# Gram of four samples as one whole-array matmul, with its diagonal blocks copied out by two engines

### What is the reference?

```python
e = stack([tbl_f[ids[:, f]] for f in range(26)], axis=1)      # 2048 x 26 x 128
combined = concatenate([dense[:, None, :], e], axis=1)        # 2048 x 27 x 128
gram = einsum('bfd,bgd->bfg', combined, combined)             # 2048 x 27 x 27
z = concatenate([dense, gram[:, iu, ju]], axis=1)             # the 351 pairs above the diagonal
h = relu(concatenate([z, dense], axis=1) @ W_top1 + b_top1)   # 607 -> 512
h = relu(h @ W_top2 + b_top2)                                 # 512 -> 256
y = h @ W_top3                                                # 256 -> 1
```

### What was edited?

`embT` now has 32 columns for each sample, 27 vectors and 5 columns that VectorE sets to zero once, and the four samples of the four partition groups are neighbours. One matmul takes them together: 128 weight columns, 4 x 27 moving columns, 128 x 108 results in PSUM, of which the four diagonal blocks are wanted. A bank holds four such matmuls, so a Gram step is cut into four quarters that alternate between the two banks. After each quarter ScalarE copies the blocks of partition groups 0 and 1 to `gram`, VectorE those of groups 2 and 3, and TensorE waits for both before it writes the bank again. In `LAST` the steps "V" now stand ahead of the first "G", and the first "C" stands right behind its "G". The buffer `wd` shares memory with `h1`, so that its load waits for the earlier use of that buffer.

```diff
@@ -41,6 +41,7 @@
     GROUPS = [range(g, min(g + 4, NGV)) for g in range(0, NGV, 4)]
     NG = len(GROUPS)
     QB = 16
+    QG = 4
     NP = F * (F - 1) // 2
     ZC = 3
...
@@ -65,8 +66,8 @@
     FIRST = [("O", 0), ("G", (0, 0)), ("C", (0, 0)), ("W", 0), ("G", (0, 1)), ("C", (0, 1)), ("T", (1, 0)), ("O", 1),
              ("W", 1), ("T", (1, 1)), ("O", 2), ("W", 2), ("T", (1, 2)), ("O", 3), ("G", (1, 0)), ("C", (1, 0)), ("O", 4),
              ("W", 3), ("G", (1, 1)), ("C", (1, 1)), ("O", 5), ("D", 0), ("T", (0, 0)), ("O", 6), ("T", (0, 1)), ("O", 7)]
-    LAST = [("T", (0, 2)), ("V", 0), ("G", (0, 0)), ("V", 1), ("V", 2), ("C", (0, 0)), ("G", (0, 1)), ("Z", 0),
-            ("C", (0, 1)), ("T", (1, 0)), ("L1", 0), ("L1", 1), ("T", (1, 1)), ("D", 0), ("T", (1, 2)), ("L2", 0),
+    LAST = [("T", (0, 2)), ("V", 0), ("V", 1), ("V", 2), ("G", (0, 0)), ("C", (0, 0)), ("G", (0, 1)), ("C", (0, 1)),
+            ("Z", 0), ("T", (1, 0)), ("L1", 0), ("L1", 1), ("T", (1, 1)), ("D", 0), ("T", (1, 2)), ("L2", 0),
             ("G", (1, 0)), ("C", (1, 0)), ("L2", 1), ("G", (1, 1)), ("C", (1, 1)), ("L3", 0)]
     T_FIRST = [2, 5, 7]
...
@@ -103,7 +104,7 @@
         emb = [sb_(f"emb{s}", [P, NGV, D]) for s in range(2)]
 
 
-        embT = sb_("embT", [P, TILES, P * F + 32 - F])
+        embT = sb_("embT", [P, TILES, P * 32])
         hotT = sb_("hotT", [P, NX, N])
...
         y = sb_("y", [P, U * TILES])
         wz_hi = sb_("wz_hi", [ZP, ZC, H1], fp32r)
         wz_lo = sb_("wz_lo", [ZP, ZC, H1], fp32r)
-        wd = sb_("wd", [P, H1])
+        wd = h1[:, 0:2, :].rearrange("p m n -> p (m n)")
         wd_hi = sb_("wd_hi", [P, H1], fp32r)
         wd_lo = sb_("wd_lo", [P, H1], fp32r)
...
@@ -207,7 +207,8 @@
 
 
         TU = TILES * NG // 2
-        GU = TILES
+        GS = QB // QG
+        GU = TILES * 2 * GS // 2
         WU = NB // 2
 
...
@@ -270,6 +271,7 @@
                 elif k == NX + 2:
                     sp.dma_start(stage[s][:, :], w_top2.rearrange("(k p) n -> p k n", p=P)).then_inc(s_stage[s], 16)
                 else:
+                    sp.wait_ge(s_lo, NX + 3)
                     sp.dma_start(wd[:, :], w_top1[0:D, :]).then_inc(s_stage[s], 16)
                     sp.dma_start(stage[s][:, 0:H1], w_top1[D + NP:, :]).then_inc(s_stage[s], 16)
...
@@ -372,7 +373,7 @@
 
         def embT_of(f, n, t):
 
-            return embT[:, t, 0:P * F].rearrange("p (b f) -> p f b", f=F)[:, f:f + n, :]
+            return embT[:, t, :].rearrange("p (q j f) -> p f j q", j=J, f=32)[:, f:f + n, :, :]
 
 
...
@@ -389,6 +390,15 @@
                 lot = slice(i % 2 * R, i % 2 * R + R)
                 last = copy(pairs[:, :, OFF[f]:OFF[f] + F - 1 - f],
                             src[lot, i // 2 * P:(i // 2 + 1) * P].rearrange("p (j f) -> p j f", f=32)[:, :, f + 1:F])
+            return last
+
+        def copy_gram(copy, t, b, s, quads):
+
+            at = t * Q + b * QB + s * QG
+            for j in quads:
+                lot = slice(32 * j, 32 * j + 32)
+                last = copy(gram[lot, :, at:at + QG].rearrange("p f r -> p r f"),
+                            gp[s % 2][lot, 0:QG * J * F].rearrange("p (k j f) -> p k j f", j=J, f=F)[:, :, j, :])
             return last
 
         @block.vector
@@ -436,12 +446,21 @@
                 dve.wait_ge(op_free, (u + 1) * NX)
                 if before(u, -1):
                     dve.wait_ge(gp_full[1], u * GU)
+                else:
+                    for t in range(TILES):
+                        nc.vector.memset(embT[:, t, :].rearrange("p (b f) -> p b f", f=32)[:, :, F:], 0.0)
                 for t in range(TILES):
-                    nc.vector.tensor_copy(embT_of(NGV, NX, t), hotT[:, :, t * P:(t + 1) * P]).then_inc(hot_moved, 1)
+                    nc.vector.tensor_copy(embT_of(NGV, NX, t), hotT[:, :, t * P:(t + 1) * P].rearrange("p x (j q) -> p x j q", j=J)
+                                          ).then_inc(hot_moved, 1)
                 if not before(u, -1):
                     make_hot(1, 1)
                 for step, a in steps(u):
-                    if step == "D":
+                    if step == "C":
+                        t, b = a
+                        for s in range(GS):
+                            dve.wait_ge(gp_full[s % 2], u * GU + (t * 2 + b) * GS // 2 + s // 2 + 1)
+                            copy_gram(nc.vector.tensor_copy, t, b, s, (2, 3)).then_inc(gp_free[s % 2], 1)
+                    elif step == "D":
 
                         if before(u, -1):
...
@@ -544,7 +563,7 @@
                         copy(denseT[:, :, t * Q:(t + 1) * Q],
                              tp[b][:, 0:P].rearrange("p (j q) -> p j q", q=Q))
                     copy(embT_of(vectors[0], len(vectors), t),
-                         tp[b][:, 0:len(vectors) * P].rearrange("p (f b) -> p f b", b=P)
+                         tp[b][:, 0:len(vectors) * P].rearrange("p (f j q) -> p f j q", j=J, q=Q)
                          ).then_inc(tp_free[b], 1)
 
...
@@ -582,10 +601,9 @@
                             turned(u + 1, t, part)
                     elif step == "C":
                         t, b = a
-                        act.wait_ge(gp_full[b], u * GU + t + 1)
-                        at = t * Q + b * QB
-                        copy(gram[:, :, at:at + QB].rearrange("p f r -> p r f"),
-                             gp[b][:, 0:QB * F].rearrange("p (q f) -> p q f", f=F)).then_inc(gp_free[b], 1)
+                        for s in range(GS):
+                            act.wait_ge(gp_full[s % 2], u * GU + (t * 2 + b) * GS // 2 + s // 2 + 1)
+                            copy_gram(copy, t, b, s, (0, 1)).then_inc(gp_free[s % 2], 1)
                     elif step == "O":
                         if before(u, 1):
...
@@ -718,15 +735,16 @@
                             for i in range(2):
                                 pe.wait_ge(tp_free[i], u * TU + ((t + 1) * NG + 1 - i) // 2)
                             pe.wait_ge(hot_moved, u * TILES + t + 1)
-                        wait(pe, gp_free[b], u * GU + t)
-
-                        for q in range(QB):
-                            for j in range(J):
-                                at = (j * Q + b * QB + q) * F
-                                last = nc.tensor.matmul(gp[b][32 * j:32 * j + 32, q * F:(q + 1) * F],
-                                                        embT[:, t, at:at + 32], embT[:, t, at:at + F],
+                        for s in range(GS):
+                            n = (t * 2 + b) * GS // 2 + s // 2
+                            wait(pe, gp_free[s % 2], 2 * (u * GU + n))
+                            for k in range(QG):
+                                q = b * QB + s * QG + k
+                                four = embT[:, t, q * J * 32:(q + 1) * J * 32]
+                                last = nc.tensor.matmul(gp[s % 2][:, k * J * F:(k + 1) * J * F],
+                                                        four, four.rearrange("p (j f) -> p j f", f=32)[:, :, 0:F],
                                                         start=True, stop=True)
-                        last.then_inc(gp_full[b], 1)
+                            last.then_inc(gp_full[s % 2], 1)
                     elif step == "O":
                         if before(u, 1):
...
```

More of the change, by code:

```diff
@@ L131, in dlrm_tower_kernel @@
                  h2[:, :, :].rearrange("p m n -> p (m n)")]
-        assert VC * D <= M1 * N <= F * R and NX * N + VC * D <= P * F and H1 <= M2 * N
+        assert VC * D <= M1 * N <= F * R and NX * N + VC * D <= P * 32 and H1 <= M2 * N
         first_hot = embT[:, 1, 0:NX * N].rearrange("p (x n) -> p x n", n=N)
@@ L158, in dlrm_tower_kernel @@
         s_zero = sem("s_zero")
-        s_pad = sem("s_pad")
         s_rowi = sem("s_rowi")
@@ L319, in _ @@
             nc.gpsimd.iota(row_i[:, :], [[1, VC]], base=0, channel_multiplier=VC).then_inc(s_rowi, 1)
-            nc.gpsimd.memset(embT[:, :, P * F:], 0.0).then_inc(s_pad, 1)
             pool.wait_ge(s_zero, 1)
@@ L699, in _ @@
             pe.wait_ge(s_ident, 1)
-            pe.wait_ge(s_pad, 1)
             for k in range(NX):
@@ L745, in tower @@
                         for b in range(2):
-                            pe.wait_ge(gp_free[b], (u + 1) * GU)
+                            pe.wait_ge(gp_free[b], (u + 1) * 2 * GU)
                     for i in V_STEPS[a]:
@@ L821, in last_tower @@
                     pe.wait_ge(wp_free[b], (U - 1) * WU)
-                pe.wait_ge(gp_free[0], U * GU)
+                pe.wait_ge(gp_free[0], U * 2 * GU)
                 layer_1_dense(0)
                 layer_1_dense(2)
-                pe.wait_ge(gp_free[1], U * GU)
+                pe.wait_ge(gp_free[1], U * 2 * GU)
                 for i, vectors in enumerate(LAST_V):
```

### What did one profiled run look like?

One profiled execution on the slowest core, in us unless ns is written; L12 is line 12 of the kernel. 1 busy time (PEld: TensorE's weight loads), 2 busy tenths in 40 slices (PEclk: granted clock), 3 DMA queues, 4 the chain that ended last, 5 costly groups with the idle time before them and its releaser, 6 DMA issues.

```text
span 729.4 us, 14555 instructions
## 1 busy us (share of the span) xinstructions
PE 419.5 (58%) x6264; PEld 376.7 (52%) x6264; DVE 202.0 (28%) x219; ACT 243.7 (33%) x518; POOL 278.2 (38%) x297
## 2 busy tenths in 40 slices
PE   1645174462927639185481935729376392844887
PEld 1544062451917529184471935629265381844887
DVE  2455042160312504124040431404213061230213
ACT  1341061160603506044160531506133070420863
POOL 7617707235071441705326062350715417063000
PEclk9696575685867959577595875959668595675999
DMA  5452132021020210202111020210202102011000
GB/s 156 163 159 57 51 99 69 23 55 44 20 69 13 62 36 26 68 4 69 29 47 50 0 76 22 54 43 15 72 11 65 32 15 53 4 45 25 4 2 3
DMA packets 21271, 34.81 MB, mean 48 GB/s; under 512 B 8370, under 2 KB 10930, under 8 KB 21241
## 3 DMA queue, kind: packets, MB, share of 16 engines
q0 software_dynamic: 9216, 18.89, 10.3%
q1 hardware_dynamic: 11881, 15.46, 7.0%
q10 hardware_dynamic: 144, 0.01, 0.0%
HBM read 34.33 MB, written 0.01 MB: 47 GB/s over the span
## 4 chain that ended last, share of the span: by engine, by line
PE 49%; issue 38%; DMA 5%; ACT 5%; DVE 2%; SPq 1%; ACTq 0%; DVEq 0%
PE op L672 15%; PE gp L726 15%; PE wp L681 9%; DMA idx_hot<-in_ids_hot 5%; PE tp L696 4%; PE wp L767 2%; ACT pairs L507 2%; ACT embT L507 1%; PE wp L802 1%; SPq L264 1%; ACT hotT L507 1%; PE wp L672 1%; DVE pairs L390 0%; DVE hot L411 0%; DVE embT L440 0%
## 5 line engine op out<-in xcount | busy, mean ns | idle before, releaser
L350 POOL DMA_INDIRECT emb<-in_tbl,idx x288 | 277.2, 963 | 385.3 <-DMA idx<-in_ids 287.3
L726 PE MATMUL gp<-embT 128*32 128x27 f32 x4096 | 111.3, 209 | 261.2 <-issue 260.3
L726 PEld LDWEIGHTS gp<-embT 128*32 128x32 f32 x4096 | 81.1, 125 | 293.0 <-issue 290.5
L411 DVE TENSOR_TENSOR hot<-ip,row 125x2048 fp32r<-125x2048 f32 x56 | 127.8, 2289 | 244.3 <-PE op L672 186.2
L672 PE MATMUL op<-hot,tab_hi 125*128 125x256 f32 x480 | 138.9, 319 | 26.0 <-DVE tab_lo L422 14.0
L507 ACT ACTIVATE gram<-gp 128x432 f32<-128x432 f32 x32 | 30.2, 945 | 333.8 <-PE gp L726 333.8
L672 PE MATMUL op<-hot,tab_lo 125*128 125x256 f32 x480 | 133.4, 308 | 0.0
L672 PEld LDWEIGHTS op<-hot,tab_hi 125*128 125x128 f32 x480 | 105.3, 219 | 29.0 <-issue 25.3
L672 PEld LDWEIGHTS op<-hot,tab_lo 125*128 125x128 f32 x480 | 105.3, 219 | 0.7 <-issue 0.7
L507 ACT ACTIVATE embT<-tp 128x512 f32<-128x512 f32 (+1 forms) x80 | 87.0, 1192 | 0.7 <-PE tp L696 0.5
L475 DVE TENSOR_TENSOR pairs_lo<-wp,pairs_hi 117x512 fp32r<-117x512 f32 (+1 forms) x14 | 7.2, 552 | 146.4 <-ACT pairs_hi L507 146.4
(11 more groups left out here) (136 smaller groups left out, 442.1 us busy)
## 6 DMA issues: line engine op xcount, KB each, us to landing
idx_hot<-in_ids_hot SPq DMA_DIRECT2D x32, 256.0 KB
emb<-in_tbl,idx POOLq DMA_INDIRECT x288
emb<-in_dense SPq DMA_DIRECT2D x16, 64.0 KB
h<-in_tbl SPq DMA_DIRECT2D x2, 500.0 KB
gram<-in_tbl SPq DMA_DIRECT2D x2, 500.0 KB
embT<-in_tbl SPq DMA_DIRECT2D x2, 500.0 KB
emb<-in_tbl SPq DMA_DIRECT2D x2, 500.0 KB
h<-in_W_top SPq DMA_DIRECT2D x1, 512.0 KB
```

The source lines that it names most:

```text
L350: nc.gpsimd.indirect_dma_start(emb[t][:, f, :], None, tables[f - 1], bass.IndirectOffsetOnAxis(ap=idx[t][:, f - 1:f], axis=0),).then_inc(s ...
L411: nc.vector.tensor_tensor(hot[k % 2][:, :, :], indices.unsqueeze(1).broadcast_to([VP, VC, N]), row[0:VP, :].unsqueeze(2).broadcast_to([VP, ...
L726: last = nc.tensor.matmul(gp[b][32 * j:32 * j + 32, q * F:(q + 1) * F], embT[:, t, at:at + 32], embT[:, t, at:at + F], start=True, stop=True)
```

### How fast was the old version?

| | us |
|---|---|
| time, median of 3 runs | 426.25 (426.18 to 426.69) |
| span of the profiled execution | 729.4 |
| TensorE matmuls busy in the profile | 419.5 (58%) |
| GpSimd busy | 278.2 (38%) |
| ScalarE busy | 243.7 (33%) |
| VectorE busy | 202.0 (28%) |

### What did the forecast say?

TensorE and GpSimd were taken to bound the kernel closely; 70 us more matmul time and about 1 us more waiting a step, half or more hidden, plus a 4 to 5 us tail, gave plus 20 us: 446 us, 415 to 485.

### Did it help?

Change in run time: +26.3%.

The kernel after takes 537.68 us (median of 4 runs, 537.46 to 542.59), the kernel before beside it 426.47 us: a ratio of 1.263 (95% interval 1.257 to 1.269), 111.2 us more. The prediction had 446, in a range of 415 to 485.

What follows compares the result with a forecast made beforehand.

Steps and rivals of the forecast that it cites:

- the timed kernel is held by TensorE and GpSimd close together: Timed loop: TensorE and GpSimd bound it closely; gathers start 1.25 us apart, 45 us a unit, 360 of the 426 us.
- the idle time at issue is the profiler's: Gram's matmuls: nearly all of the profile's 261.2 us idle at issue is absent when timed; undisturbed, 32 steps take 41 us.
- The forecast's rival: Gram's issue idle time also in timed run, say 80 us: 80 go, 70 return partly hidden, about 405 us; faster 0.22.
- a wide record costs 0.11 us, 70 us in all more: Gram matmuls with 128 weight columns: about 0.11 us a record; a step becomes 3.5 us, plus 2.2, 70 us in all.
- half or more of the added time vanishes beside the gathers: Loop: half or more of TensorE's added time expected to hide beside GpSimd's gathers, as TensorE has some slack there.
- the tail pays 4 to 5 us: Tail of the kernel: expected to pay its added time in full, 4 to 5 us.
- TensorE may wait about 1 us more a step: Gram step: VectorE's 2.29 us comparison often precedes its copies and only two banks exist, so TensorE may wait about 1 us more.
- the copies become shorter, two of about 0.26 us for each engine and quarter: Gram copies out of PSUM: two of about 0.26 us for each engine and quarter, in place of 0.95 us.

### Why was the prediction right in direction and wrong in size?

Main cause. The loss comes from the new copies, and most of it from VectorE's copies standing behind a one-hot comparison of 2.29 us in VectorE's queue. With its copies moved ahead of that comparison, and nothing else changed, the kernel took 471.6 us in place of 537.7, 66 us less, and TensorE's wait for VectorE's copies fell from 61.2 to 13.6 us.

Against the 424.6 us that the kernel before took beside the experiments, the kernel after is 113 us longer (111 in its own comparison). With the wide matmuls and the old single copy by ScalarE, which leaves out the extraction of the diagonal blocks, the kernel took 439.2 us: 15 us for the wide matmuls, and 98 us for the copies on top. In the other order, with the small matmuls and the new copies, it took 543.0 us: 118 us for the copies, and 5 us less for the wide matmuls on top. So the shares don't add up to a fixed sum, but the copies carry nearly all of it either way.

By busy and idle time of TensorE, in profiles whose spans fit the timed runs (idle is the span less the busy time):

| kernel | span | TensorE busy | idle |
|---|---|---|---|
| before, second profile | 422.4 | 343.1 | 79.3 |
| wide matmuls, one copy | 436.6 | 389.5 | 47.1 |
| wide matmuls, new copies, copies ahead of the comparison | 469.6 | 401.1 | 68.5 |
| after | 535.8 | 425.5 | 110.3 |
| small matmuls, new copies | 542.8 | 398.4 | 144.4 |

From the second row to the fourth, 99 us: 63 us are more idle time, and for 36 us more the same 3192 matmuls are busy. The granted clock between 120 and 400 us is 0.99 with one copy and 0.92 after: the kernel after has stretches at 0.50 behind its waits, the lower of TensorE's two levels (1.2 of 2.4 GHz), in which 11 matmuls ran in 2 us where 18 ran at 1.00. In the whole trace TensorE is busy for 85 us at 0.50, against 24 us with one copy; since one-hot matmuls follow each other every 0.21 us at 0.50 and every 0.12 us at 1.00, that makes an estimated 27 of the 36 us. So what follows a wait paid again here. The Trainium skill ("TensorE: Matmul & The Clock Gate", What's actually happening) says that the throttled state is the default and that activity releases it; the rows of the kernels with the same matmuls agree, with 0.92 where the waits stand and 1.00 where VectorE's copies were moved ahead. The mean clock is no measure of these waits alone: with the new layout only, small matmuls and one copy by ScalarE, it was 0.92 in the same stretch of a run of 424 us.

Point by point:

- That the timed kernel is held by TensorE and GpSimd close together, and that the idle time at issue is the profiler's: right that the timed kernel doesn't have it; why that one profiled execution had it stays open. A second profile of the kernel before has a span of 422.4 us, 8.0 us of such idle time, and a chain that is 55% GpSimd's gathers. The forecast's rival, a gain from fewer records in a timed run that waits for issue, had no ground.
- That a wide record costs 0.11 us, 70 us in all more: right as a sum of work. It was 0.12 us a record, 1024 records in 120.4 us without waits, against 57.5 us for the small ones, 63 more. A record of 128 weight columns cost about as much with 108 moving columns as the kernel before paid with one (0.95 us for eight). The small ones took 10 ns each (128 records in 1.29 us), with four in a row going to four groups of partitions. The Trainium skill ("TensorEngine Tiling (Array Packing)", Key Properties) states that different tiles can load weights and multiply in parallel; the 10 ns fit that, but no run here puts the four into one group, so the reason isn't shown.
- That half or more of the added time vanishes beside the gathers, and the tail pays 4 to 5 us: right that it vanishes, wrong in where the rest is paid. With the wide matmuls and one copy, 63 us of work moved the time by 14.6 us. The last gather ended no later than before (392.1 against 393.1 us), so beside the gathers all of it vanished; the stretch behind the last gather grew from 29.3 to 44.6 us, so the tail paid 15 us in place of 4 to 5. 32 us of TensorE's idle time were used up, and its other work took 17 us less (busy time rose by 46, not by 63), with the granted clock between 120 and 400 us up from 0.96 to 0.99.
- The step that failed is the wait: "TensorE may wait about 1 us more a step", put into the same sum and the same slack. 70 us of matmuls and 32 us of waits were cut to 20 us in all, four fifths gone, where the forecast had argued for "half or more". The wait was 61.2 us over 32 steps, 1.9 us a step, and there was no slack left for it: with the wide matmuls and one copy the chain that ended last is 73% TensorE, where it had been 55% GpSimd. So the waits went into the time in full, as 63 us more idle time, and with them came the 36 us of longer busy time; the last gather ended 82 us later than with one copy. Before the change VectorE copied no results of the Gram; after it, nearly every step needs VectorE in its midst, behind a comparison that is longer than the step's first half (2.29 against 1.93 us) and that itself starts late, since it waits for ScalarE. The comparison and the two banks were in the prediction; what they cost together was guessed at 1 us and not worked out step by step.
- That the copies become shorter, two of about 0.26 us for each engine and quarter: too low, they took 0.345 us. The row it came from writes its results side by side, the Gram copy writes them 64 elements apart; no run shows whether that is the reason. A step has four quarters, so the copies take 2.8 us on each of two engines in place of 0.93 us on one. Their length alone wasn't the cause, since the run with the copies ahead has the same copies.

About 33 of the 98 us of the copies remain with the copies ahead of the comparison. 21 are idle time, 13.6 of them in waits of the first unit, whose order was left as it was, and 4.7 in waits for ScalarE's copies; 12 are longer busy time, of which an estimated 5 go to the clock (35 us busy at 0.50, against 24), and the rest stays open. That the first unit would give back its part with an order of its own wasn't tried, nor were more banks.

With the small matmuls and the new copies the kernel took 543.0 us, no less than with the wide ones: the Gram's matmuls became 75 us shorter, but TensorE's idle time grew by 34 us and its other matmuls took 48 us longer, at a granted clock of 0.80 in place of 0.92. So the matmul's form didn't matter in this kernel once the copies were there.

### What carries over to other kernels?

When a second engine is put on the path of a producer with two buffers, look first at what stands ahead of its new work in its queue, and work out when each buffer comes free: here the 2.29 us comparison ahead of the copies cost 66 us, and all that the copies cost besides 33 us. Slack can be spent once: here the wide matmuls took 32 us of TensorE's idle time beside the gathers, and then the 61 us of waits found none. If a profiled span is far from the timed run (729 against 426 us), profile again before costing anything from its shares.

### What had not been expected of the hardware

- One profiled execution of the kernel before was 303 us longer than its timed run; TensorE stood idle at issue for 260 us before the Gram's matmuls, most of it while GpSimd issued gathers. The next profile of the same kernel, with as many records, was not (422.4 us, 8.0 us at issue).
- With the new copies, shorter matmuls went with a lower granted clock: between 120 and 400 us it was 0.80 with the small matmuls and 0.92 with the wide ones, in nearly the same time. TensorE also waited longer with the small ones, so the two aren't told apart.
- A copy of 32x108 out of PSUM with results 64 elements apart took 0.345 us on ScalarE and 0.344 us on VectorE, the copy of 128x432 on ScalarE, with its results as far apart, 0.93 us: the eight small ones that each engine has in a step make 2.8 us, on two engines, in place of 0.93 us on one.
